# Two PSUM banks for each half of a memory retrieval, the small attention on four, and the set-up and the keys moved, in a two-layer decoder kernel

## The chip, the cores and the metric

The kernel runs on one core of a Trainium2 chip. The metric is the device time of one execution in microseconds, taken as the median of several. Its engines are TensorE (PE, with its weight loads as PEld), VectorE (DVE), ScalarE (ACT), GpSimd (POOL) and SyncE (SP, which issues the DMAs). PSUM has eight banks, numbered 0 to 7.

## The reference

A pre-norm decoder of two layers on x of 4 rows x 256 tokens x 256, each part added to x:

```python
x = x + bitlinear_attention(ln(x))        # 16 heads of 16, ternary weights, int8 activations, causal
x = x + softmax(Q K^T)-map(ctx) of ln(x)  # the map comes from ctx alone
x = x + one_of_8_experts(ln(x))
x = x + memory_retrieval(ln(x))           # below
x = x + cross_attention(ln(x), ctx)       # keys and values from ctx alone, normalised heads
x = x + rope_attention_and_moe(ln(x))     # 32 heads; 32 experts, top 8

# memory_retrieval: 8 heads of 128, a memory of 256 rows
Q = layernorm(hidden) @ Wq.T; K, V from layernorm(memory)
for _ in range(3):
    scores = einsum('bhsd,hnd->bhsn', xi, K) * beta
    xi = einsum('bhsn,hnd->bhsd', entmax15(scores), V)
out = xi @ Wo.T
```

`entmax15(x)` is square(clip(x/2 - tau, 0)), where tau makes the squares sum to one; the kernel finds tau by five iterations.

## The kernel before

Phase A holds the first layer, the memory retrieval and the cross attention, batch row by batch row; phase B (rope attention) and phase C (experts) follow and are not touched by the change.

Phase A starts with a **set-up** on every engine: SP loads ten tensors under one semaphore `loaded` (constants CST, vectors VEC, the four attention weights WF, memory MEM, its key and value weights MWKV, context CTXT, x and so on) and nine more under `loaded_late`. VectorE takes the absolute mean of WF (L448), normalises the memory (L452 to L464) and rounds the weights to ternary (L467 to L475); TensorE and ScalarE make the memory's keys MK and values MV (L976 to L992).

Then come six **turns**. A turn has up to three threads on each engine. R is the work of one row outside the retrieval: `part13` (the map of the context, ln1, quantised attention, map, expert) and `part56` (keys and values of ctx, ln5, cross attention, its projection). A and B are the two halves, of four heads each, of `part4`, the memory retrieval. The turns are: start (R = part13 of row 0), first (part4 of row 0; R = part13 of row 1), middle, twice in a loop (part4 of row b; R = part56 of row b-1, then part13 of row b+1), last (part4 of row 3; R = part56 of row 2) and end (R = part56 of row 3). On each engine a string of letters in the table `ORDER` merges the threads, one letter a step; W on TensorE is a filler, a 128x512 bf16 matmul (L1003) into a bank that is free at the time. A turn ends with a barrier at which SP clears 106 semaphores (L227).

Of a half's retrieval, each of three steps has: the **scores** of four heads, each two matmuls (L1224), VectorE's move with the maximum (L650), ScalarE's Relu into `ms` (L921); five **iterations** of tau for all heads at once (ScalarE's clip L934, VectorE's statistics L668 and update L672 to L689, GpSimd's root L436 in the first three); the **weights**: Relu (L939), then for each head TensorE's transposes (L1235), ScalarE's square into `wT` (L945), TensorE's mix with MV (L1241) and ScalarE's copy into `xi` (L950). All of a half's PSUM work is in one bank, 6 or 7:

```python
# PE, scores of head j            # PE, weights of head j
if j == 0: ...                    if j:
else:                                 pe.wait_ge(sem["mx_sb"], k)
    pe.wait_ge(sem["sc_sb"],      # transposes into bank 6 + half
               s * HH + j)        # then the mix into the same bank
```

The **small attention** (`attend`, 16 heads of 16 in four groups of four) runs in R: scores of a pair of heads (L1104) into banks 0 and 1 or 2 and 3, VectorE's maximum (L513), the queries turned with the maximum in them (L1087, bank 4; ScalarE's copy L825), transposed scores less the maximum (L1054) into banks 0 to 3, ScalarE's exponential (L832), the weighted sum (L1072, bank 5).

Of the kernel before, what the change touches and what calls it, by code (L numbers as in the profile page):

```python
# [8 lines left out]
ALU = mybir.AluOpType  # L9
# [3 lines left out]
P = 128  # L13
# [30 lines left out]
def columns(table):  # L44
    at, out = 0, {}
    for name, n in table:
# [18 lines left out]
        "WWRWWRWWWWWWWWRRWWWRWWWWWWRRWWWRRWRRRWWRRRRRRWWRRRRRRWWRRWWWWRRWWRRWWWWRWWRRWWWRWWWWWWWWWWWWWWWRWWWR"  # L65
        "WWWWWWWWWWWWWWRWWWRRWWWRWWWR"
    ),
    "first pe": (
        "WWWWWWWWWWWWWWWWWWWWWWWWRWWRAWWWWABABABRABRWWABRABWWWWRRWWWRRWWWRWWRRWWWWRWWWWWWWWRRWWWRRRWWRWWWWWWW"
        "WRRWWWWWWRRRWWWWWWWWWWRBWRWBWWBRRBRBRBWWWBRBWWBRABWWAWWABAWWABARWAWWWARAWWWWWWAWWWWWWWAWRWWWAWWWWWWW"  # L70
        "WWWWWWWWWWWWWWWWWWRWWWWWWWWWWWWWWWWWWWWWWWWWWWWWWWWWWWWWWWWWWWWWWWWWWWWWBWWWWWWBWWWBWWWBWWBWWWBWWWBW"
        "WWBABRABARAWWABAWWABAWWARAWWWWWWWAWWWWWWARWWWWWWWWWWWWWWWWWWWWWWWWWWWWWWWWWWWWWWWWWWWWWWWWWWWWWWWWWW"
        "WWWWWWWWWWWWWWWWWWWWWWWWWWWWWWWWWBRWWWWWWWBABWWWABABAWWABABABAWWA"
    ),
    "first pool": (
        "ARRBABBAABRBABAARBBABAA"
    ),
    "first dve": (
        "AARARRRRRRRRRABABABAABBABBABABARBRBBRBBBARBAABBRBBABAABRBBABBBRBABABBBAARAAAAAAAAAAAABRRBBRBBBRBBBRR"
        "ABRABBRABBBAAABAABBABBABAABAABABBABBAABBABRBBAARAAAAAARAAAAARRBBRBBBBBBBRARBABRBABBBAAABAABBABBABAAB"  # L80
        "AAABBABBAABAAABBABBAABAAAAAAAAARRRAA"
    ),
    "first act": (
        "RRBAAABABABRABRABRBARBBBBRRAABBRBBAARRBBBBARRBBABBAARBBBBRBRRAABARABRBARBARABABRABAAAABAABAABARAABBA"
        "BBAABBBBRAAAABBBBAABBABBABBBBAABAABBAABAABBABAAABRAARABAABAABABBABBAABBBBAAAABBBBAAAABRBBBAAAABAAAAB"
        "BBABAAABABABAABABABA"
    ),
    "middle pe": (
        "WWWWWWWWWWWWWWWWWWWWWWWWWRAWWWABABABWWWWWWWWWABWWWWWWWABWWWWAWWWWWWWWWWWWWWWWWWWWWWBWWWWWWWWWWWWWWWW"
        "WWWWWWWWWWWWWWRWWWWWWWWWWWWRWWWWWWWWWWWWWWWWWWWWWWWWWWWWWWWWWWWWWWWWWWWWWWRRWWWRARWWARARARARAWWARWAW"  # L90
        "WARRARARBRAWWWBWWBRBWWBRBWWBRBWWBRRBRRBWWWWWWBWRRWWRRWWWWWWWWRWWWWRAWWWWWWWWARAWWWRAWWAWWWAWWAWWWAWW"
        "WAWWWWWWWWARRWWWAWRBWWWWWARWBWWBWWWBWWBWWWBWWBRBRBWWWRBRRRWBRRRBWRRRRRRWWWWWRWWRWRWWWWRRRWWWWRRWWWWR"
        "RWWRRWWWWRWWWWRAWWWWWWARWWWRAWWWAWWABWAWRBRBABABRBRBRBRAR"
    ),
    "middle pool": (
# [1774 lines left out]
```

## Time and profile before

| | |
|---|---|
| median of 3 runs | 2204.91 us (2204.32 to 2212.14) |
| profiled execution, its own time | 2209.13 us |
| its span, mean granted TensorE clock | 2207.3 us, 0.919 |
| busy: PE, DVE, ACT, POOL | 1914.9, 1277.0, 982.5, 308.5 us |
| phase A | 0 to 1337 us |
| phases B and C | 1337 to 2207 us |

The busy time is that of all instructions of an engine, fillers included, so that a busy TensorE is not a TensorE at work on the result. The profiled execution is one more execution, not one of the three runs. Within a turn no engine is full, so a busy share tells little; the order of time and what each instruction waited for tell more.

### The profile page before, as it was taken

The page shows a single profiled execution, that of the slowest core. Times are in us where ns is not written, and L with a number is a line of the kernel's source. Part 1 is how long each engine was busy: PE and PEld are TensorE (multiplying, and loading weights), DVE is VectorE, ACT ScalarE, POOL GpSimd, SP SyncE. Part 2 cuts the span into 40 slices and gives each one's busy share as a digit, 9 for nine tenths or more (in the row PEclk, how much of TensorE's full clock was granted, in tenths as well). Part 3 has the DMA queues.
Part 4 walks back from the last instruction along what each step waited for, and adds up shares of the span by engine and source line. Part 5 has one row for each costly group of instructions (what it writes and reads, how often), then busy time and mean ns, then how long its engine had stood idle before and what let it go on. Part 6 is the DMA issues. An engine that isn't in the chain of part 4 may idle for free. (4 is left out here: it accounts for less than half of the span.)

```text
span 2207.3 us, 27514 instructions
## 1 busy us (share of the span) xinstructions
PE 1914.9 (87%) x9013; PEld 1201.8 (54%) x9013; DVE 1277.0 (58%) x3690; ACT 982.5 (45%) x2487; POOL 308.5 (14%) x235
## 2 busy tenths in 40 slices
PE   3888887887887888988978786999999988999997
PEld 2444554454555445454544444777777764555554
DVE  3246764777855777748667436877777742223223
ACT  2226766367761587625677022555554531101110
POOL 1001110312102211113111202221212200000000
PEclk9787999989878899699899978999999997999999
DMA  4000000000000000000000004000000001222222
GB/s 184 1 1 1 1 1 1 1 1 1 1 1 1 0 1 1 1 1 1 1 1 1 0 1 172 1 1 1 1 1 1 1 30 64 84 94 72 83 87 99
DMA packets 15162, 54.94 MB, mean 25 GB/s; under 512 B 2197, under 2 KB 2453, under 8 KB 13113
## 3 DMA queue, kind: packets, MB, share of 16 engines
q1 hardware_dynamic: 15032, 53.33, 6.7%
q8 instruction: 67, 1.10, 0.2%
q14 instruction: 63, 0.51, 0.1%
HBM read 52.13 MB, written 1.20 MB: 24 GB/s over the span
## 5 line engine op out<-in xcount | busy, mean ns | idle before, releaser
L1003 PE MATMUL PS<-IDB 128*128 128x512 bf16 x1545 | 409.6, 407 | 53.7 <-SPq L227 30.9
L934 ACT ACTIVATE mcl<-ms,nt 128x256 f32<-128x256 f32 x768 | 327.7, 498 | 79.6 <-DVE nt L689 36.4
L668 DVE BATCH_NORM_STATS2 bst<-mcl 128x6 f32<-128x512 f32 x384 | 258.8, 698 | 89.0 <-ACT mcl L934 80.0
L1003 PEld LDWEIGHTS PS<-IDB 128*128 128x128 bf16 x1545 | 156.8, 103 | 233.4 <-issue 85.1
L436 POOL TENSOR_TENSOR mroot<-mS,CST 128x8 f32<-128x8 f32 x72 | 117.8, 1637 | 585.6 <-DVEq L674 585.6
L1682 DVE TENSOR_TENSOR AC<-PS,WB 128x512 f32<-128x512 f32 x64 | 44.3, 692 | 249.7 <-PE PS L1767 249.7
L1445 ACT ACTIVATE fp<-fp,fn 128x128 f32<-128x128 f32 (+1 forms) x256 | 114.4, 447 | 138.4 <-DVE fn L1406 137.6
L1720 ACT ACTIVATE SG<-PS 128x512 f32<-128x512 f32 x66 | 39.4, 597 | 305.3 <-PE PS L1760 305.3
L1241 PE MATMUL PS<-wT,MV 128*128 128x256 f32 x384 | 114.9, 429 | 22.2 <-ACT wT L945 21.5
L1361 POOL TENSOR_TENSOR QR<-T 128x512 f32<-128x512 f32 x64 | 81.2, 1269 | 320.0 <-DVE T L1379 320.0
L1224 PE MATMUL PS<-MK,xi 128*128 128x256 f32 x384 | 105.3, 402 | 23.3 <-ACT ms L921 19.4
L1760 PE MATMUL PS<-HT,CW 128*128 128x512 f32 x256 | 115.9, 595 | 9.8 <-SPq L227 9.8
L396 POOL TENSOR_TENSOR rs_a<-ve_a,CST 128x2 f32<-128x2 f32 (+1 forms) x44 | 75.1, 1709 | 336.4 <-DVEq L485 336.4
L1487 PE MATMUL PS<-HT,BWQ 128*128 128x512 f32 x256 | 120.4, 592 | 0.5 <-DVE T L1379 0.5
L1509 PE MATMUL PS<-BWO,OT 128*128 128x256 f32 x512 | 115.2, 379 | 0.0
L1767 PE MATMUL PS<-HT,CW 128*128 128x512 f32 x256 | 115.1, 592 | 0.0
L1775 PE MATMUL PS<-CW,AC 128*128 128x256 f32 x512 | 114.4, 379 | 0.0
L1775 PEld LDWEIGHTS PS<-CW,AC 128*128 128x128 f32 x512 | 97.3, 190 | 23.5 <-issue 11.5
L1241 PEld LDWEIGHTS PS<-wT,MV 128*128 128x128 f32 x384 | 74.2, 208 | 59.4 <-ACT wT L945 45.8
L921 ACT ACTIVATE ms<-PS,mnb 128x256 f32<-128x256 f32 x192 | 79.5, 471 | 57.3 <-DVE mnb L650 56.9
L1406 DVE CUSTOM_DVE_ANT_0 fp<-PS,causal 128x128 f32<-128x128 f32 (+1 forms) x256 | 81.2, 354 | 41.1 <-PE PS L1530 38.9
L1530 PE MATMUL PS<-KR,QR 128*128 128x128 f32 (+1 forms) x512 | 104.9, 328 | 0.0
(296 smaller groups left out, 3205.6 us busy)
## 6 DMA issues: line engine op xcount, KB each, us to landing
WB<-scratch SPq DMA_DIRECT2D x35, 512.0 KB, 4.0
CW<-in_cw SPq DMA_DIRECT2D x35, 384.0 KB, 3.1
BWQ<-in_bwq SPq DMA_DIRECT2D x4, 1024.0 KB, 11.3
BWO<-in_bwo SPq DMA_DIRECT2D x4, 1024.0 KB, 13.2
VEC<-in_vec SPq DMA_DIRECT2D x1, 1477.0 KB, 7.1
ms<-in_wf SPq DMA_DIRECT2D x1, 1024.0 KB, 8.5
xi<-in_mwkv SPq DMA_DIRECT2D x1, 1024.0 KB, 11.1
X<-in_x SPq DMA_DIRECT2D x1, 1024.0 KB, 12.8
```

The lines of the kernel that those rows point to most:

```text
L436: nc.gpsimd.tensor_tensor(mroot[:, own], mS2[:, own], cst("half")[:, 0:UH], ALU.pow).then_inc(sem["root"], 1)
L668: V.bn_stats(bst[:, h0 + j], pair.rearrange("p t n -> p n t")).then_inc(sem["sq"], 1)
L934: ins = A.activation(mcl[:, half, k % 2, t], ms[:, u], ACT.Relu, bias=nt[:, u:u + 1])
L1003: mm(PS[:, spare["bank"], :], IDB[:], IDB[:].unsqueeze(1).to_broadcast([P, 4, P]), start=True, stop=True, skip_group_check=True)
L1224: ins = mm(PS[:, 6 + half, t * MN:(t + 1) * MN], xi[:, h0 + j, t * P:(t + 1) * P], MK[:, h0 + j], start=True, stop=True, skip_group_check= ...
L1241: ins = mm(PS[:, 6 + half, 0:S], MV[:, n, h * MD:(h + 1) * MD], wT[:, half, n], start=(n == 0), stop=(n == MN // P - 1))
L1445: ins = A.activation(fp[:, n % 5, at:at + w], fp[:, n % 5, at:at + w], ACT.Exp, bias=fn[:, n % 5, qt:qt + 1], scale=-1.0, accum_out=fsum[: ...
L1487: ins = mm(bank, w, HT[:, cc, half * TH:(half + 1) * TH], start=(cc == 0), stop=(cc == CD - 1))
L1509: ins = mm(bank[:, 0:D], OT[:, i % 2, h, t * P:(t + 1) * P], BWO[:, i // 2, h], start=(h == 0), stop=(h == REP - 1))
L1760: ins = mm(PS[:, half, :], wg[:, cc], HT[:, cc, half * 512:half * 512 + 512], start=(cc == 0), stop=(cc == CD - 1))
L1767: ins = mm(PS[:, 2 + half, :], wu[:, cc], HT[:, cc, half * 512:half * 512 + 512], start=(cc == 0), stop=(cc == CD - 1))
L1775: ins = mm(PS[:, 4 + t // 2, (t % 2) * D:(t % 2 + 1) * D], AC[:, k % 2, t * P:(t + 1) * P], parts(w)[2], start=fresh and t % 2 == 0, stop= ...
```

## The change

- A half has two banks, 6 and 4 or 7 and 5 (`HALF_BANKS`). Scores alternate between them and wait for the Relu of the head before the last; both pairs of queries (`mq`) are projected without a wait between. Of the weights, transposes go to the first bank and the mix to the second, the transposes of head j+1 are issued ahead of the mix of head j, and the squares go to `mcl`, of which there are two a half, in place of `wT`.
- Banks 4 and 5 are then taken in memory turns. There the small attention is `attend_narrow`, on banks 0 to 3: scores in 0 and 1, scores less the maximum in 2 and 3, turned queries in 0, the sum in 2. Start and end keep `attend`. Fillers in memory turns run only while a half has a bank to spare: emitted ones go from 334 to 191 (first), 292 to 166 (a middle turn), 365 to 245 (last); 81 to 54 in the start, 181 to 112 in the end.
- The update of tau waits only for what it needs and has points at which other work may go between; an iteration without root has three dependent instructions for four.
- The set-up is made of threads of the start turn: R is part13 of row 0, A the map of the context and then the memory's preparation, B the quantisation of the weights. Loads have semaphores by group (ctx, x, wf, mem, gate, late); WF is the ninth load.
- The keys and values of ctx are a generator of their own, `kv`, at the end of R: in the first turn for row 0, in a middle turn for row b, in the last for row 3. `part56` begins with ln5. At a turn's end 111 semaphores are cleared.
- All strings of `ORDER` are new.

The core of the diff:

```diff
-            loads = [(CST, a["const"]), (VEC, a["vec"]), (WF, a["wf"]), (MEM, a["mem"]), (MWKV, a["mwkv"]),
-                     (CTXT, a["ctxt"]), (XWQ, a["xwq"]), (X, a["x"]), (MASK, a["mask"]), (IDB, a["identb"])]
+            HALF_BANKS = ((6, 4), (7, 5))
+            ctx_loads = [(IDB[:], a["identb"]), (CTXT[:, 0:1], a["ctxt"][:, 0:1]), (XWQ[:], a["xwq"]), (VEC[:, few_of], a["vec"][:, few_of]),
+                         (CST[:, ident_of], a["const"][:, ident_of]), (CST[:, rest_of], a["const"][:, rest_of])]
+            x_loads = [(RA.xb[:], a["x"][:, 0:QT]), (MASK[:], a["mask"])]
+            wf_loads = [(WF, a["wf"])]
+            mem_loads = [(MEM[:], a["mem"]), (VEC[:, many_of], a["vec"][:, many_of]), (MWKV, a["mwkv"])]
...
-                alone("start", part13(0))
-                turn("first", 0, part13(1))
+                turn("start", dict(zip("RAB", start)))
+                eng.wait_ge(loaded_late, 16 * len(late_loads))
+                with_memory("first", 0, in_turn(part13(1), kv(0, s1)))
                 with eng.Fori(1, B - 1) as b:
-                    turn("middle", b, both_parts(part56(b - 1), part13(b + 1)))
-                turn("last", B - 1, part56(B - 2))
-                alone("end", part56(B - 1))
+                    with_memory("middle", b, in_turn(part56(b - 1), part13(b + 1), kv(b, s1)))
+                with_memory("last", B - 1, in_turn(part56(B - 2), kv(B - 1, s5)))
+                turn("end", {"R": part56(B - 1, True)})
...
 # DVE, an iteration without root
-                                ch(V.reciprocal(of(mt[:, 1]), mean))
-                                ch(V.scalar_tensor_tensor(of(mt[:, 2]), spread, 1.0, of(mt[:, 1]), ALU.subtract, ALU.mult))
-                                ch(V.scalar_tensor_tensor(of(mt[:, 2]), mean, float(MN), of(mt[:, 2]), ALU.mult, ALU.add))
+                                share = ch.put(V.reciprocal(of(mt[:, 1]), mean))
+                                base = ch.put(V.scalar_tensor_tensor(of(mt[:, 0]), mean, -0.5, of(nt), ALU.mult, ALU.add))
+                                yield "step"
+                                ch.need(share)
+                                step = ch.put(V.scalar_tensor_tensor(of(mt[:, 2]), spread, 1.0, of(mt[:, 1]), ALU.subtract, ALU.mult))
...
 # ACT, the weights of a half
+                        for j in range(HH + 1):
+                            k = s * HH + j
+                            if j < HH:
+                                yield f"w{s}.{j}"
+                                act.wait_ge(sem["w_ps"], k + 1)
+                                A.activation(flat(mcl[:, half, k % 2]), PS[:, HALF_BANKS[half][0], :],
+                                             ACT.Square).then_inc(sem["w_sb"], 1)
+                            if j + 2 < HH:
+                                yield "weights"
+                                weights(j + 2)
+                            if j:
+                                yield "state"
+                                act.wait_ge(sem["mx_ps"], k)
+                                A.activation(xi[:, h0 + j - 1], PS[:, HALF_BANKS[half][1], 0:S], ACT.Copy).then_inc(sem["mx_sb"], 1)
...
 # PE, attend_narrow, group g
+                            if i == 0:
+                                pe.wait_ge(sem["q_sb"], g + 1)
+                                if g:
+                                    pe.wait_ge(sem["av_sb"], g)
+                            else:
+                                pe.wait_ge(sem["s_exp"], 2 * g + 1)
+                            less_maximum(sem, g, i, causal, dca, 2)
+                            if g + 1 < GR:
+                                yield f"{step}{g + 1}.{i} scores"
+                                if i == 1:
+                                    pe.wait_ge(sem["s_max"], 2 * (g + 1) + 1)
+                                scores(sem, g + 1, i, causal, 0)
+                        yield f"{step}{g} sum"
...
 # PE, part4
-                            else:
-                                pe.wait_ge(sem["sc_sb"], s * HH + j)
+                            if j >= 2:
+                                pe.wait_ge(sem["sc_sb"], s * HH + j - 1)
                             for t in range(QT):
-                                ins = mm(PS[:, 6 + half, t * MN:(t + 1) * MN], xi[:, h0 + j, t * P:(t + 1) * P],
+                                ins = mm(PS[:, banks[j % 2], t * MN:(t + 1) * MN], xi[:, h0 + j, t * P:(t + 1) * P],
...
+                            pe.wait_ge(sem["w_sb"], k + 1)
+                            if j + 1 < HH:
+                                pe.wait_ge(sem["r_ready"], QT * (k + 2))
+                                turn_weights(k + 1)
+                                yield "mix"
                             if j:
                                 pe.wait_ge(sem["mx_sb"], k)
```

How the orders move, at three places. First TensorE at the head of the program, before (L976 is the total of the weights' sum, L979 to L992 make MK and MV, L1126 to L1135 the map of the context, L1019 turns the quantised x, L1145 is the qkv projection):

```order
L976 MATMUL PS<-qsum,CST 128x4
L979 MATMUL PS<-CST,MEM 128x128 x2
L985 MATMUL PS<-mnT,xi 128x256 x8
L992 MATMUL PS<-xi,mnT 128x512 x4
L1003 MATMUL PS<-IDB 128x512 x2
L1126 MATMUL PS<-cT,XWQ 128x256 x2
```

and now (L1168 is the filler, L1140 the total, L1189 turns x, L1352 begins the map, L1383 and L1386 are qkv):

```order
L1168 MATMUL PS<-IDB 128x512 x8
L1140 MATMUL PS<-qsum,CST 128x4
L1189 MATMUL PS<-IDB,x 128x128 x4
L1352 MATMUL PS<-CTXT,XWQ 128x256 x2
L1168 MATMUL PS<-IDB 128x512 x8
L1383 MATMUL PS<-WQ,x8T 128x512 x2
L1386 MATMUL PS<-WQ,x8T 128x256 x2
```

The qkv projection stands ahead of all but the first two matmuls of the map, and ahead of the memory's keys and values.

Second, TensorE in the first turn's last retrieval step, before (scores L1224, transposes L1235, mix L1241; L1181, L1188 and L1035 with FB are R's):

```order
L1224 MATMUL PS<-MK,xi 128x256 x2
L1003 MATMUL PS<-IDB 128x512 x7
L1224 MATMUL PS<-MK,xi 128x256 x2
L1003 MATMUL PS<-IDB 128x512 x6
L1224 MATMUL PS<-MK,xi 128x256 x2
L1188 MATMUL PS<-CST,HB 128x128 x8
L1003 MATMUL PS<-IDB 128x512 x91
L1235 MATMUL PS<-CST,ms 128x128 x4
L1035 MATMUL PS<-FB,HB 128x256 x8
L1003 MATMUL PS<-IDB 128x512 x7
L1241 MATMUL PS<-wT,MV 128x256 x2
L1235 MATMUL PS<-CST,ms 128x128 x8
```

and now (scores L1476, transposes L1462, mix L1498):

```order
L1476 MATMUL PS<-MK,xi 128x256 x4
L1168 MATMUL PS<-IDB 128x512 x5
L1476 MATMUL PS<-MK,xi 128x256 x2
L1168 MATMUL PS<-IDB 128x512 x2
L1476 MATMUL PS<-MK,xi 128x256 x2
L1168 MATMUL PS<-IDB 128x512 x98
L1462 MATMUL PS<-CST,ms 128x128 x4
L1168 MATMUL PS<-IDB 128x512 x7
L1462 MATMUL PS<-CST,ms 128x128 x4
L1498 MATMUL PS<-mcl,MV 128x256 x2
```

The first two heads' scores stand together, and a second head's transposes ahead of the first head's mix; R has nothing left here.

Third, TensorE in a group of the first turn's small attention, before (L1104 and L1108 scores, L1087 turned queries, L1054 and L1058 scores less the maximum):

```order
L1087 MATMUL PS<-CST,qp 128x128 x2
L1003 MATMUL PS<-IDB 128x512 x4
L1104 MATMUL PS<-qT,kT 128x256 x2
L1104 MATMUL PS<-qT,kT 128x128 x2
L1108 MATMUL PS<-IDB,MASK 128x2x128 x2
L1003 MATMUL PS<-IDB 128x512 x8
L1104 MATMUL PS<-qT,kT 128x256 x2
```

and now (L1228 turned queries, L1238 and L1242 scores, L1217 and L1221 less the maximum, L1251 the sum):

```order
L1228 MATMUL PS<-CST,qp 128x128 x2
L1238 MATMUL PS<-qT,kT 128x256 x2
L1238 MATMUL PS<-qT,kT 128x128 x2
L1242 MATMUL PS<-IDB,MASK 128x2x128 x2
L1217 MATMUL PS<-kT,qT 128x128 x2
L1217 MATMUL PS<-kT,qT 128x256 x2
L1221 MATMUL PS<-MASK,IDB 128x2x128 x2
L1238 MATMUL PS<-qT,kT 128x256 x2
```

No filler stands inside the group, and pairs of scores and of scores less the maximum alternate.

## Rows read from the trace of the kernel before

**Rows 1.** The page's busy times, and its group of fillers (busy, mean ns, idle before).

```profile
PE 1914.9 (87%) x9013; PEld 1201.8 (54%) x9013; DVE 1277.0 (58%) x3690; ACT 982.5 (45%) x2487; POOL 308.5 (14%) x235
...
L1003 PE MATMUL PS<-IDB 128*128 128x512 bf16 x1545 | 409.6, 407 | 53.7 <-SPq L227 30.9
```

**Rows 2.** Turns (start, first, middle, last, end): us, busy PE PEld DVE ACT POOL, clock.

```profile
0.00:139.70 139.70, 88.54 (x453) 48.46 (x453) 41.99 (x110) 27.80 (x56) 9.18 (x20) 0.85 0.19 73
139.70:388.10 248.40, 210.34 (x1034) 126.14 (x1034) 160.39 (x479) 160.06 (x381) 34.40 (x26) 0.91 0.00 1
388.10:679.20 291.10, 248.14 (x1290) 146.16 (x1290) 202.34 (x580) 173.49 (x405) 52.10 (x36) 0.88 0.00 1
...
972.60:1230.00 257.40, 214.74 (x1019) 123.08 (x1019) 172.25 (x494) 156.20 (x365) 49.26 (x31) 0.90 0.00 1
1230.00:1337.00 107.00, 84.75 (x479) 42.63 (x479) 42.94 (x101) 15.27 (x24) 17.71 (x10) 0.83 0.00 1
```

**Rows 3.** The start: WF's load (KB, us to landing); then time order (start, us).

```profile
ms<-in_wf SPq DMA_DIRECT2D x1, 1024.0 KB, 8.5
...
18.39 2.29 DVE L448 TENSOR_REDUCE qsum<-ms 128x4 f32<-128x2048 f32 x1 [18.39 <-DMA IDB<-in_identb]
...
27.29 0.16 DVE L467 TENSOR_SCALAR qscale<-PS 128x4 f32<-128x4 f32 x1 [0.15 <-DVE MEM L464]
...
31.17 1.23 DVE L475 TENSOR_SCALAR WQ<-ms 128x2048 bf16<-128x2048 f32 x1
...
43.89 0.43 DVE L493 BATCH_NORM_STATS2 st_a<-xb_a 128x6 f32<-128x256 f32 x1
...
52.23 1.06 PE L1145 MATMUL PS<-WQ,x8T 128*128 128x512 bf16 x2
```

**Rows 4.** The end of the start turn, in order of time.

```profile
132.81 0.43 DVE L625 COPY X<-xb_a 128x512 f32<-128x512 f32 x1
...
140.14 2.31 PE L1003 MATMUL PS<-IDB 128*128 128x512 bf16 x5 [7.89 <-SPq L227]
```

**Rows 5.** The end turn's head: busy time up to ln5, and ln5's first instruction.

```profile
1231.60:1253.60 22.00, 20.55 (x85) 8.80 (x83) 13.85 (x35) 0.00 (x0) 8.65 (x3) 0.96 0.00 1
...
1253.62 0.43 DVE L493 BATCH_NORM_STATS2 st_a<-xb_a 128x6 f32<-128x256 f32 x1
```

**Rows 6.** The first turn's last retrieval step, in order of time.

```profile
319.40 0.84 ACT L921 ACTIVATE ms<-PS,mnb 128x256 f32<-128x256 f32 x2
...
320.30 1.13 PE L1224 MATMUL PS<-MK,xi 128*128 128x256 f32 x4 [0.34 <-ACT ms L921]
...
323.17 1.13 PE L1224 MATMUL PS<-MK,xi 128*128 128x256 f32 x4 [0.45 <-ACT ms L921]
...
357.34 0.17 DVE L689 SCALAR_TENSOR_TENSOR nt<-mt,nt 128x8 f32<-128x8 f32 x1
...
358.45 0.43 DVE L625 COPY X<-xb_a 128x512 f32<-128x512 f32 x1
...
373.20 0.38 ACT L950 ACTIVATE xi<-PS 128x256 f32<-128x256 f32 x1 [0.48 <-PE PS L1241]
```

**Rows 7.** Busy time in that step's weights (columns as in rows 2).

```profile
357.30:373.60 16.30, 15.07 (x77) 10.31 (x75) 1.44 (x5) 10.92 (x25) 0.00 (x0) 1.00 0.00 1
```

**Rows 8.** Small attentions: busy time of the start's and a middle turn's; two of their instructions.

```profile
60.10:98.50 38.40, 36.63 (x246) 19.34 (x245) 8.19 (x16) 9.23 (x16) 0.00 (x0) 0.69 0.00 1
...
583.30:630.30 47.00, 44.85 (x262) 23.17 (x262) 33.10 (x90) 29.97 (x69) 6.69 (x5) 0.64 0.00 1
...
78.31 0.81 ACT L832 ACTIVATE pT<-PS 128x768 f32<-128x768 f32 x1 [1.31 <-PE PS L1108]
...
80.77 0.68 DVE L513 TENSOR_REDUCE qp<-PS 128x2 f32<-128x512 f32 x1
```

**Rows 9.** The granted clock in a middle turn (columns as in rows 2).

```profile
452.00:460.00 8.00, 3.72 (x23) 2.60 (x25) 6.65 (x18) 7.16 (x17) 0.89 (x1) 0.92 0.00 0
460.00:468.00 8.00, 8.00 (x30) 4.74 (x28) 4.19 (x9) 4.57 (x12) 0.74 (x1) 0.50 0.00 0
```

More of the change, by code:

```diff
@@ L87 @@
+        "BBAABBAABABAAABABBBBAABBBABBBBAB"
     ),
     "middle pe": (
[L89 to L92, printed above, removed]
@@ L340, in flat, with in_turn @@
                 return ap.rearrange("p a d -> p (a d)")
-            def both_parts(first, second):
-                yield from first
-                yield from second
-            def phase_a(eng, who, part13, part56, part4, filler=None):
-                def turn(kind, b, rest):
-                    merge(ORDER.get(kind + " " + who), {"R": rest, "A": part4(b, 0), "B": part4(b, 1)}, filler)
-                    turn_end(eng, who)
-                def alone(kind, rest):
-                    merge(ORDER.get(kind + " " + who), {"R": rest}, filler)
-                    turn_end(eng, who)
-                alone("start", part13(0))
-                turn("first", 0, part13(1))
+            def in_turn(*parts):
+                for part in parts:
+                    yield from part
@@ L571, in part13 @@
                     yield from quantise(xn, 0)
+                    if start:
+                        dve.wait_ge(quantised, 1)
                     for w in range(3):
@@ L869, in part13 @@
                     act.wait_ge(sem["ct_ps"], 1)
-                    A.activation(aT[:].rearrange("p c s -> p (c s)"), PS[:, 2, :], ACT.Copy).then_inc(sem["ct_sb"], 1)
+                    A.activation(aT[:].rearrange("p c s -> p (c s)"), PS[:, banks[4], :], ACT.Copy).then_inc(sem["ct_sb"], 1)
+                def part13(b, start=False):
+                    sem = s1
+                    if not start:
+                        yield from maps(MAP_BANKS)
                     yield "q8"
@@ L966, in part56, with kv @@
                                      ACT.Copy).then_inc(sem["ch_act"], 1)
-                phase_a(act, "act", part13, part56, part4)
+                def kv(b, last):
+                    yield from ()
+                act.wait_ge(ctx_loaded, 16 * len(ctx_loads))
+                act.wait_ge(set_up, 5)
+                phase_a(act, "act", (part13(0, True), in_turn(maps(START_BANKS), prepare()), nothing()), part13, part56, part4, kv)
             @block.tensor
@@ L989, in _ @@
[L989 to L998 removed]
+                pe.wait_ge(ctx_loaded, 16 * len(ctx_loads))
@@ L1000, in filler, with fill_in @@
+                spare = set()
                 def filler():
-                    if spare["bank"] is not None:
-                        mm(PS[:, spare["bank"], :], IDB[:], IDB[:].unsqueeze(1).to_broadcast([P, 4, P]), start=True, stop=True,
+                    if spare:
+                        mm(PS[:, min(spare), :], IDB[:], IDB[:].unsqueeze(1).to_broadcast([P, 4, P]), start=True, stop=True,
                            skip_group_check=True)
+                def fill_in(bank):
+                    spare.clear()
+                    if bank is not None:
+                        spare.add(bank)
@@ L1094, in attend @@
                                     if g:
-                                        spare["bank"] = 4
+                                        fill_in(4)
                                 if g + 1 < GR:
```

734 lines of the change are left out of this document (460 added, 274 removed).

## The prediction

> **What bounds the kernel now.** I read four views: the page's busy times, the busy time by turn, then the order of time inside a turn, and last the granted clock. TensorE is busy 87% of the span, but it isn't the bound of phase A: 1545 of its matmuls, 410 us, are fillers, written to a bank that nobody reads [rows 1]. By turn [rows 2] the start takes 139.7 us, the first turn 248.4, the two middle turns some 291 each, the last 257.4, the end 107.0; phases B and C, the other 870 us, are not touched. In a middle turn VectorE works 202 of 291 us and ScalarE 173: neither is full, and both serve three threads. So what sets these turns is a chain of short hand-overs, and the reader should see it in the last step of the first turn, where thread R has nearly run out (its last copy is at 358.45) [rows 6]: one half's scores stand 2.9 us apart (320.30, 323.17), while ScalarE's part of a head is 0.84 us, VectorE's about the same and TensorE's 1.13. Each score waits for ScalarE to have emptied the one bank of the half (0.45 us idle, released by L921). The start is another chain: VectorE does nothing until 18.39, when the last load of the first group has landed, and the first qkv matmul is at 52.23 [rows 3].
>
> **Start: set-up as threads.** The chain to the first qkv matmul needs WF, the absolute mean, the quantised weights and the quantised x. WF is now the ninth load, with some 1.8 MB up to and including it, against 2.9 MB in three loads that had landed 8.5 us after the third was issued [rows 3]. I put its landing at 9.5 us; 7.5 if bytes decide and 11 if the issues do. Then, one after another on VectorE: the sum 2.3; the quantisation of the weights, 27.29 to 32.40, 5.1; and from the first layer's statistics to the first qkv matmul, 43.89 to 52.23, 8.3, of which some 2.2 (the statistics) now lie before WF's landing [rows 3]. That gives 9.5 + 2.3 + 5.1 + 6.1 = 23.0 for 52.2, or -29. The memory's normalisation (20.68 to 27.29 on VectorE, 6.6 us with its waits) and the maps are now threads beside the attention, where VectorE and ScalarE are busy for 8.2 and 9.2 of 38.4 us [rows 8]; I charge 3 for what of them gets in the way. Were that cover gone, all 6.6 and some of ScalarE's copies would be charged. **-26**, bounds -20 and -30.
>
> **End: keys and values a turn ahead.** The end turn begins at 1230.0 [rows 2], and ln5 only at 1253.62, behind the keys and values [rows 5]. They leave this turn; some 1.5 us for the copies at its head stay: **-22**. The same work (13.85 us of VectorE, 8.65 of POOL in that stretch) is added to the end of R in the first turn, and moves to the end of R in the middle and last turns, which had it at their heads. In the last turn it waits until the cross attention is done with its keys. In the first turn R ended 29 us before the turn did [rows 2, 6], so the room is there, but VectorE goes from 160 to some 174 of 248 us [rows 2]; I take 6 us off that turn's gain.
>
> **Memory turns: two banks a half.** A head's scores now wait for the copy of the head before the last. By [rows 6] the 2.9 us become what the busiest engine needs, with VectorE and ScalarE shared by the two halves: 1.2 to 1.7. With four heads in a half, and half of the gaps already filled by the other half or R, I take -4 a step; -3 if R fills them, -5.5 if none is. Weights: from the last step length (357.34) to the last mixed copy (373.20 + 0.38) it took 16.2 us, in which ScalarE is busy 10.9 and TensorE 15.1, fillers among it [rows 6, 7]. Two banks, transposes a head ahead of the mix, and squares that don't wait for the copy make ScalarE the limit there: 10.9 and one hand-over in and out, some 12.2. So -4; bounds -3 and -6. The shorter updates take one instruction out of the chain of two of five iterations (about 0.2 us by 0.17 us a small instruction and its hand-over) and let other work go between: -1 a turn. mq of both pairs without a wait: -2 a turn. Three steps: 3 x 8 + 1 + 2 = -27 a turn; -21 in the first. Together 21 + 27 + 27 + 27, **-102**, bounds -72 and -140.
>
> **Small attention on four banks.** In these turns it loses the two banks that it had to overlap one group with the next. Alone, a group takes 38.4 / 4 = 9.6 us with TensorE busy 36.6 of 38.4 [rows 8]. On four banks TensorE may stand still for the two maxima (0.68 each) and the two exponentials (0.81 each) of a group and four crossings of some 0.4 [rows 6, 8]: 4.6 us a group at most, 18 an attention; at least nothing, where the next group's scores fill it as the diff has them. What hides it is slack: R alone would take the end turn without its keys (107 - 23 = 84) and the start from its statistics (140 - 44 = 96) and 22 of keys, about 200 us of a middle turn of 264. I take 0, with +18 twice in each middle turn as the far bound.
>
> **Fillers.** A middle turn has 166 for 292, since they now run only where a bank is spare; none stand inside the small attention. The half clock is no stranger there: the stretch 583.3 to 630.3, a causal attention of a middle turn, ran at a mean of 0.64 with TensorE busy 44.85 of 47.0 us [rows 8], and the clock fell to 0.50 also right behind a stretch in which TensorE was busy 3.72 of 8 us [rows 9]. As the chains there are made of VectorE and ScalarE, I take nothing.
>
> **Turn ends.** 132.81 + 0.43 to 140.14 is 6.9 us for 106 semaphores [rows 4]; five more cost about 0.3 in each of six turns: **+2**.
>
> **Sum.** -26 - 22 - 102 + 2 = -148. The profiled execution took 2209.1 us, so 2061 for it; it lies 4 above the median of the runs, 2204.9, so I forecast **2057** for that. Own range, from the bounds and a quarter of the attention's: 2012 to 2110.
>
> **The rivals.**
> *A. R isn't hidden.* If VectorE and ScalarE already do R's work in those gaps, a shorter hand-over only moves R's work to another place. For it: a middle turn is 43 us longer than the first, and its VectorE works 42 us more [rows 2]. Against it: in the first turn VectorE is idle for 88 us. Then only the last step of a turn, where R is silent, gains its 8, with 2 at the head: -40 for the four, -26 - 22 + 2 beside it: 2204.9 - 86 = 2119. Chance 0.13.
> *B. The halves mesh.* With two banks each half always has something ready, and a middle turn falls to 246 us, where VectorE would be at 82%. -45 a turn: -180 - 26 - 22 + 2 = -226, 1979. For it: nothing on any engine is full. Against it: the iterations, 34 us from the last scores to the last step length [rows 6], are chains of their own. Chance 0.09.
> *C. The two halves already cover each other* and the change doesn't do what it says in the turns: only start and end count, -46: 2159. For it: of a score's idle time much is filled by the other half's iterations. Against it: [rows 6], where that half is iterating too and the gap stands. Chance 0.07.
> *D. Slower: the narrow attention becomes R's chain and the bound of the middle turns.* Each of its four hand-overs a group (4.6 us, above) also queues behind one or two retrieval instructions on VectorE or ScalarE (0.4 to 0.7 us each [rows 6, 8]), 4.4 more; 9 a group, 36 an attention, four attentions in the two middle turns: +144 for the 54 that they gained. 2204.9 + 144 - 26 - 22 - 48 + 2 = 2255. It decides from 94 / 16 = 5.9 us a group. For it: TensorE would idle in short pieces just where fillers are taken out; [rows 9] shows the clock at half after such a stretch. Against it: 200 of 264 us of R. Chance 0.05.
> The Trainium skill, "TensorE: Matmul & The Clock Gate", section "A second HAM failure mode: psum-queue depth-cycling", says of a kernel that cycles through PSUM banks that TensorE idles briefly between its groups, often enough to swing its clock between its two levels and lose throughput. That speaks against this change and is rival D's side; by it the time would be 2255 and not 2057. The trace agrees as far as 452 to 468 goes [rows 9], and disagrees where the clock is low with TensorE busy [rows 8].
>
> **How the numbers follow.** The forecast has 0.66, the rivals 0.13, 0.09, 0.07 and 0.05. The range, 1990 to 2130, holds the forecast's own range, all of rival A, and a part of B; C, D and the rest of B are left out. A measurement of this kernel can tell about 0.5%, 11 us, from no change. All cases but D are faster by more than that; with something for what I overlook: faster 0.93, same 0.02, slower 0.05.
>
> **What would show it.** Right: the first qkv matmul near 23 us; the end turn near 85; in the last step of the first turn, scores of a half under 2 us apart and the weights in 12 to 13; first turn near 227, middle near 264 to 266, last near 230. Wrong: scores that wait for VectorE's maximum or ScalarE's copy as long as before (C); middle turns over 280 with VectorE's idle time as it was (A); small attentions of over 60 us in a middle turn, PE released by its maximum and exponential (D); a first qkv matmul after 30, which would make WF's landing or VectorE's order the step that failed.

## The result, and the profile after

The changed kernel takes 2032.76 us (median of 4 runs, 2030.16 to 2033.84) against 2208.52 for the kernel before in the runs beside it: a ratio of 0.9202, with a 95% interval of 0.9175 to 0.9228. That is 176 us less, where 148 were forecast; 2032.8 lies inside the range of 1990 to 2130, 24 us under the forecast.

The page's busy times and its group of fillers now read as follows [rows 1]:

```profile
span 2031.0 us, 26172 instructions
...
PE 1768.3 (87%) x8402; PEld 1153.5 (57%) x8402; DVE 1240.8 (61%) x3690; ACT 976.4 (48%) x2487; POOL 308.0 (15%) x233
...
L1168 PE MATMUL PS<-IDB 128*128 128x512 bf16 x934 | 256.1, 420 | 45.0 <-SPq L251 24.6 <-issue 12.4 <-DMA CST<-in_const 5.5
```

TensorE's share is the same 87%, with 611 fillers fewer: the share said nothing of the bound. Busy time by turn, columns as in [rows 2], start, first, both middle turns, last, end:

```profile
0.00:119.50 119.50, 87.22 (x426) 49.09 (x426) 41.79 (x110) 26.37 (x56) 9.20 (x18) 0.80 0.23 88
119.50:345.40 225.90, 178.44 (x897) 113.34 (x897) 165.63 (x514) 157.68 (x381) 43.65 (x30) 0.86 0.00 1
345.40:603.50 258.10, 220.40 (x1164) 138.54 (x1164) 192.31 (x580) 172.92 (x405) 51.83 (x36) 0.86 0.00 1
603.50:854.90 251.40, 209.34 (x1164) 133.51 (x1164) 191.80 (x580) 172.59 (x405) 51.83 (x36) 0.90 0.00 1
854.90:1075.20 220.30, 182.09 (x899) 112.22 (x899) 165.06 (x494) 154.46 (x365) 49.09 (x31) 0.90 0.00 1
1075.20:1161.00 85.80, 67.16 (x404) 35.83 (x404) 29.08 (x66) 15.60 (x24) 9.26 (x9) 0.78 0.00 1
```

The whole gain stands in this table; phases B and C take their 870 us as before.

| turn | before | after | measured | forecast |
|---|---|---|---|---|
| start | 139.7 | 119.5 | -20 | -26 |
| first | 248.4 | 225.9 | -22 | -21 |
| middle | 291.1 | 258.1 | -33 | -27 |
| middle | 293.4 | 251.4 | -42 | -27 |
| last | 257.4 | 220.3 | -37 | -27 |
| end | 107.0 | 85.8 | -21 | -22 |

The forecast has 2 us more for the six turn ends beside this column.

The head of the start in order of time (start, us) answers to [rows 3]:

```profile
10.70 2.29 DVE L505 TENSOR_REDUCE qsum<-ms 128x4 f32<-128x2048 f32 x1 [10.70 <-DMA ms<-in_wf]
12.90 0.42 DVE L568 BATCH_NORM_STATS2 st_a<-xb_a 128x6 f32<-128x256 f32 x1
...
14.98 3.57 DVE L514 TENSOR_SCALAR ms<-ms,qrec 128x512 f32<-128x512 f32 x4
...
15.28 1.09 POOL L419 MEMSET kp<- 128x1024 f32 x1
...
24.87 1.23 DVE L521 TENSOR_SCALAR WQ<-ms 128x2048 bf16<-128x2048 f32 x1
...
24.88 3.46 PE L1168 MATMUL PS<-IDB 128*128 128x512 bf16 x8
...
28.18 0.60 PE L1383 MATMUL PS<-WQ,x8T 128*128 128x512 bf16 x2
...
112.02 0.43 DVE L711 COPY X<-xb_a 128x512 f32<-128x512 f32 x1
```

WF has landed at 10.7. The statistics of x come behind its sum and not ahead of it, the four quantisations take 3.57 us, GpSimd clearing tensors beside them, and the qkv projection stands behind eight fillers while its weights are ready at 26.1. From there to the last copy it is 84.3 us, for 81.0 before.

The first turn's last retrieval step, in order of time, and the busy time of its weights (columns as in rows 2), answers to [rows 6, 7]:

```profile
283.10 1.13 PE L1476 MATMUL PS<-MK,xi 128*128 128x256 f32 x4
...
284.62 1.13 PE L1476 MATMUL PS<-MK,xi 128*128 128x256 f32 x4
...
319.45 0.17 DVE L785 SCALAR_TENSOR_TENSOR nt<-mt 128x8 f32<-128x8 f32 x1
...
330.00 0.38 ACT L1106 ACTIVATE xi<-PS 128x256 f32<-128x256 f32 x1 [0.48 <-PE PS L1498]
```

```profile
319.40:330.50 11.10, 9.70 (x54) 7.67 (x53) 3.00 (x9) 8.93 (x23) 0.00 (x0) 1.00 0.00 1
```

A half's last two scores are 1.5 us apart for 2.9, with no wait named, and the weights take 10.9 us from the last step length (319.45) to the end of the last copy (330.38), for 16.2.

### The profile page after: what moved, and what is told of

Same layout as the page of the kernel before. It is cut to its first block and busy times, and to the rows that moved or that the text cites. A ratio compares the mean times of both kernels' runs of the same rounds, so it can differ in the third digit from the quotient of the medians.

```text
span 2031.0 us, 26172 instructions
## 1 busy us (share of the span) xinstructions
PE 1768.3 (87%) x8402; PEld 1153.5 (57%) x8402; DVE 1240.8 (61%) x3690; ACT 976.4 (48%) x2487; POOL 308.0 (15%) x233
## 5 line engine op out<-in xcount | busy, mean ns | idle before, releaser
L1168 PE MATMUL PS<-IDB 128*128 128x512 bf16 x934 | 256.1, 420 | 45.0 <-SPq L251 24.6
L1168 PEld LDWEIGHTS PS<-IDB 128*128 128x128 bf16 x934 | 97.2, 106 | 164.4 <-issue 81.4
L1498 PE MATMUL PS<-mcl,MV 128*128 128x256 f32 x384 | 101.7, 395 | 12.5 <-ACT xi L1106 11.7
L1670 DVE CUSTOM_DVE_ANT_0 fp<-PS,causal 128x128 f32<-128x128 f32 (+1 forms) x256 | 81.2, 355 | 41.8 <-PE PS L1794 39.6
L1217 PE MATMUL PS<-kT,qT 16*128 16x256 f32 (+1 forms) x512 | 88.2, 493 | 20.1 <-ACT kT L993 13.1
L1773 PEld LDWEIGHTS PS<-BWO,OT 128*128 128x128 f32 x512 | 97.2, 190 | 13.2
L1476 PE MATMUL PS<-MK,xi 128*128 128x256 f32 x384 | 94.9, 387 | 8.0 <-ACT ms L1073 5.1
```

What stands on the lines that cost most here:

```text
L1168: mm(PS[:, min(spare), :], IDB[:], IDB[:].unsqueeze(1).to_broadcast([P, 4, P]), start=True, stop=True, skip_group_check=True)
L1498: ins = mm(PS[:, banks[1], 0:S], MV[:, n, h * MD:(h + 1) * MD], mcl[:, half, k % 2, n], start=(n == 0), stop=(n == MN // P - 1))
L1773: ins = mm(bank[:, 0:D], OT[:, i % 2, h, t * P:(t + 1) * P], BWO[:, i // 2, h], start=(h == 0), stop=(h == REP - 1))
```

## The experiments

What had to be found out was the 33 us by which the memory turns gained more than forecast (135 for 102). The theory was the forecast's own, chains of hand-overs in the halves; the rivals were R and its new place, the new order tables, the loosened updates, and the clock. Every kernel below ran once, but for the last, which ran four times; the clock of a row is TensorE's granted one, as a share of the full one.

**The halves alone, and R alone.** Four kernels leave one part out of the two middle turns, each with its kernel's own order (the letters of a thread that isn't there do nothing):

```diff
-                    with_memory("middle", b, in_turn(part56(b - 1), part13(b + 1), kv(b, s1)))
+                    with_memory("middle", b, iter((0,)))                                  # halves alone
+                    turn("middle", {"R": in_turn(...), "A": iter((0,)), "B": iter((0,))})  # R alone
```

> The changed kernel without thread R in the two middle turns (it leaves out the cross attention of rows 0 and 1, and the first layer and the keys of rows 2 and 3; two tensors that R would fill are set to zero at the head). What stands is the two halves of a retrieval with two banks each. Theory (the halves' own chains of hand-overs set the turn, and R fits beside them): a middle turn of about 175 us, and 25 or more below the same cut of the kernel before. Rival (the gain of the middle turns comes from R and its new place, the halves cover each other with one bank too): within 10 us of the same cut of the kernel before, both about 195.

> The kernel before with the same cut: no thread R in the two middle turns. One bank a half. Theory: about 200 us a middle turn (the first turn's 248 less 46 us of R's VectorE and ScalarE work), 25 or more above the changed kernel's. Rival: about 195, within 10 of it.

> The changed kernel with R alone in the two middle turns (it leaves out the memory retrieval of rows 1 and 2). The small attentions are on four banks, with no fillers in these turns. Theory (R has slack: 84 + 96 + 22 = about 200 us, and the narrow attention adds between nothing and 18 us for each of two): 200 to 235 us. Rival D of the prediction (the narrow attention is R's chain and is dear): over 260.

> The kernel before with R alone in the two middle turns (it leaves out the memory retrieval of rows 1 and 2). Attentions on six banks. Theory: about 200 us a middle turn, from the start's and the end's lengths, and R would have 90 us of slack. The narrow attention's price is the difference of the two R-alone kernels: 0 to 36 us a turn by the theory, more by rival D.

The first middle turn of each, busy time by engine, columns as in rows 2: halves alone of the kernel before, then of the change; R alone of the kernel before, then of the change.

```profile
389.70:645.30 255.60, 168.96 (x662) 96.07 (x662) 131.04 (x393) 143.19 (x341) 31.41 (x21) 0.83 0.00 1
```

```profile
345.70:561.00 215.30, 118.69 (x522) 79.34 (x522) 122.05 (x393) 142.56 (x341) 31.41 (x21) 0.79 0.00 1
```

```profile
386.00:611.10 225.10, 181.70 (x934) 94.13 (x932) 73.63 (x187) 35.54 (x64) 20.47 (x15) 0.77 0.00 1
```

```profile
343.80:573.80 230.00, 135.29 (x642) 79.85 (x642) 73.80 (x187) 36.92 (x64) 20.56 (x15) 0.60 0.00 0
```

The second middle turns are 259.7, 218.0, 221.2 and 228.3. So the halves alone fell by 41 us a turn, for 33 and 42 of the whole turn. R alone became 6 us longer, for two small attentions on four banks and a clock of 0.60 for 0.77. Adding R to the halves costs 35 us in the kernel before (292 less 258) and 38 in the change (255 less 217): the gain isn't R's, and R as a whole, with its narrow attention and its new place, costs 3 us a turn more than before. Both theories hold for the difference, and rival D has its price: 6 us a turn where it needed some 47 (94 in the two middle turns). The levels were off, though: both kernels' halves alone were longer than I had put them, 258 and 217 for 200 and 175, and R alone took 223 before the change for some 200. VectorE is busy for 51 and 57% of these turns and ScalarE for 56 and 66%, and no other thread is in the way: they are the halves' own chains.

**The same order for both.** Next the halves alone in one simple order, a step of A and a step of B by turns on every engine, without fillers; then with one of the old waits put back into it:

```diff
+                    merge({"pe": "A", "act": "A", "pool": "A", "dve": "AAA"}[who] + "AB" * 600,
+                          {"A": part4(b, 0), "B": part4(b, 1)})
# alt_scores; b is no int in the middle turns, which are a loop
-                            if j >= 2:
+                            if j >= 2 and isinstance(b, int):
                                 pe.wait_ge(sem["sc_sb"], s * HH + j - 1)
+                            if j and not isinstance(b, int):
+                                pe.wait_ge(sem["sc_sb"], s * HH + j)
# alt_weights; ScalarE's copy then stands right behind its square
-                            if j + 1 < HH:
-                                pe.wait_ge(sem["r_ready"], QT * (k + 2))
-                                turn_weights(k + 1)
-                                yield "mix"
...
                             ins.then_inc(sem["mx_ps"], 1)
+                            if j + 1 < HH:
+                                yield "mix"
+                                pe.wait_ge(sem["mx_sb"], k + 1)
+                                pe.wait_ge(sem["r_ready"], QT * (k + 2))
+                                turn_weights(k + 1)
```

> The kernel before, middle turns with the two halves alone (R left out: cross attention of rows 0 and 1, first layer of rows 2 and 3) and in a new order, the same for all kernels of this group: on every engine one step of half A, then one of half B, no fillers. So the halves are in step by order, and nothing but the banks, the waits and the updates differs. With its own order the halves alone took 256 to 260 us, half B some 23 us behind half A in the last retrieval step. Theory (the waits for the one bank): still 245 to 260 us, 27 or more above alt_after. Rival (the new order tables, which bring the halves in step, gave what the forecast lacked): 235 or less, and within 20 of alt_after.

> The changed kernel with the same cut and the same alternating order, no fillers in the middle turns. With its own order the halves alone took 215 to 218 us. Theory: 210 to 225. Rival: as theory, but within 20 of alt_before.

> As alt_after, but in the middle turns a head's scores wait for the copy of the head before, as in the kernel before (two banks are there, but only one is in use at a time). Theory: 4 us a step, 12 a turn above alt_after (bounds 9 and 17). Rival (the two halves cover each other's waits): under 5.

> As alt_after, but the transposes of the next head wait for the copy of the mixed state of this one, and the copy follows the square at once, as in the kernel before. Theory: 4 us a step, 12 a turn above alt_after (bounds 9 and 18). Rival (ScalarE sets the weights with one bank too): under 5.

| halves alone, a middle turn | own order | by turns |
|---|---|---|
| kernel before | 255.6, 259.7 | 269.0, 270.0 |
| the change | 215.3, 218.0 | 251.3, 252.3 |
| the change, scores wait as before | | 261.8, 262.6 |
| the change, weights wait as before | | 255.7, 258.2 |

The first middle turn by turns, of the kernel before and of the change:

```profile
393.10:662.10 269.00, 86.94 (x356) 65.56 (x356) 133.57 (x393) 144.06 (x341) 31.09 (x21) 0.66 0.00 0
```

```profile
342.60:593.90 251.30, 81.92 (x356) 68.91 (x356) 122.61 (x393) 141.43 (x341) 31.12 (x21) 0.63 0.00 0
```

The levels of alt_before and alt_after are over both their ranges; the difference of 18 us is the rival's (under 20) and not the theory's (27 or more). By turns, banks, waits and updates are worth 18 us: 10 from the scores (12 forecast, 9 to 17), 5 from the weights (12 forecast, 9 to 18; the rival had under 5) and 2 or 3 that are left for the updates, the queries and what the parts do together, which no run tells apart. Neither story alone fits: putting the halves in step does nothing that can be seen for the kernel before, which is 12 us slower than in its own order; and at an order alike for both the change has less than half of its 41 us. (The steps themselves are cut finer in the change, so the two orders are alike and not the same.) The other 23 us lie in what differs between the two columns: the own orders, the fillers, and with them TensorE's clock (0.63 to 0.66 here, 0.79 to 0.83 in the own orders). That a good order does more with the second bank is the likeliest reading, and it is argued.

**One old wait in the change's own order, R and all.** alt_weights had the old wait in its first and last turns too, where order and R are the change's own, and these were 241 us each against 226 and 220. So the edit was run by itself:

> The changed kernel, whole and in its own order, where only the weights wait as before in all four memory turns: the next head's transposes for the copy of this head's mixed state, the copy right behind the square. In the kernel of the alternating group that had this edit, the first and the last turn, which kept their own order and R, were 242 and 241 us against 226 and 215 to 220. Theory (the second bank of the weights is the largest term, 16 to 26 us a memory turn and not the 12 of the forecast): 65 to 100 us in all, 2098 to 2133, the middle turns 272 to 284. Rival (12 a turn, as forecast, and R takes up the rest in the middle turns): 2070 to 2090.

It took 2110.6, 78 us more, inside the theory's range. First, middle, middle, last:

```profile
119.20:360.60 241.40, 183.28 (x897) 113.87 (x897) 165.96 (x514) 159.22 (x381) 43.64 (x30) 0.85 0.00 1
360.60:634.30 273.70, 223.35 (x1164) 139.00 (x1164) 192.11 (x580) 174.87 (x405) 51.83 (x36) 0.86 0.00 1
634.30:913.20 278.90, 224.97 (x1164) 141.31 (x1164) 192.17 (x580) 175.07 (x405) 51.83 (x36) 0.84 0.00 1
913.20:1153.40 240.20, 190.41 (x899) 113.23 (x899) 164.99 (x494) 155.86 (x365) 49.09 (x31) 0.88 0.00 1
```

15, 16, 28 and 20 us a turn; VectorE's and ScalarE's busy time are within 3 us of the change's. Of the 28 some 6 are not the weights': that turn's causal small attention took 40.6 us at a clock of 0.71, and in the change 34.3 at 0.90 (below). In the first turn half of it lies in the last step's weights, 18.9 us from the last step length to the end of the last copy for 10.9, and half in the two steps before:

```profile
326.60 0.17 DVE L785 SCALAR_TENSOR_TENSOR nt<-mt 128x8 f32<-128x8 f32 x1
...
345.12 0.38 ACT L1104 ACTIVATE xi<-PS 128x256 f32<-128x256 f32 x1 [0.57 <-PE PS L1490]
```

The weights' second bank is the largest term that was measured, 15 to 21 us a turn.

**The old update.**

```diff
-                                share = ch.put(V.reciprocal(of(mt[:, 1]), mean))
-                                base = ch.put(V.scalar_tensor_tensor(of(mt[:, 0]), mean, -0.5, of(nt), ALU.mult, ALU.add))
-                                yield "step"
-                                ch.need(share)
...
+                                ch(V.reciprocal(of(mt[:, 1]), mean))
+                                ch(V.scalar_tensor_tensor(of(mt[:, 2]), spread, 1.0, of(mt[:, 1]), ALU.subtract, ALU.mult))
+                                ch(V.scalar_tensor_tensor(of(mt[:, 2]), mean, float(MN), of(mt[:, 2]), ALU.mult, ALU.add))
...
+                            yield "step"
```

> The changed kernel with the update of tau as before: each instruction waits for the one ahead of it, four dependent ones in an iteration without root; other work has the same places to go between, and the order is unchanged. Theory: 1 us a memory turn, 4 in all (the alternating kernels leave 2 a turn for it): 2034 to 2045. Rival (VectorE's freedom to put other work between the small instructions is where the 31 us came from that the forecast lacked in the memory turns): 5 to 10 us a turn, 2053 to 2073.

2073.7: 41 us more, just over the top of the rival's range. The first turn and a middle one:

```profile
119.70:351.60 231.90, 178.26 (x897) 112.06 (x897) 171.27 (x514) 158.13 (x381) 43.48 (x30) 0.87 0.00 1
351.60:617.10 265.50, 226.38 (x1164) 139.65 (x1164) 199.21 (x580) 174.03 (x405) 51.91 (x36) 0.83 0.00 1
```

The four memory turns are 6, 7, 18 and 9 us longer; of the 18 some 8 are again the clock in the causal small attention (42.0 us at 0.68 for 34.3 at 0.90), so 6 to 10 a turn are the update's. VectorE's instructions are as many as after (514, 580), and added one by one they are as long (217 us in the middle turn for 216), but they keep it busy 5.6 and 6.9 us longer: small instructions that each wait for the one ahead overlap less. These two turns lost about as much, 6 and 7 us.

**No fillers in the memory turns.**

```diff
-                    spare.add(banks[1])
...
-                        spare.add(banks[0])
```

> The changed kernel without any fillers in the four memory turns (start and end keep theirs). Theory (VectorE's and ScalarE's chains set these turns, a half TensorE clock costs little): each memory turn within 8 us of 226, 258, 251 and 220. Rival (the clock sets part of it; the alternating kernels, without fillers, ran at 0.63 to 0.66 and were 35 us a turn slower than the change's own order): 15 to 30 us more in each, 2093 to 2150 in all.

2057.8, 25 us more; first, middle, middle, last:

```profile
116.60:345.80 229.20, 143.57 (x706) 99.61 (x706) 165.47 (x514) 157.91 (x381) 43.66 (x30) 0.75 0.00 1
345.80:613.80 268.00, 198.91 (x998) 134.58 (x998) 191.76 (x580) 173.54 (x405) 51.82 (x36) 0.74 0.00 1
613.80:883.00 269.20, 198.23 (x998) 134.53 (x998) 191.67 (x580) 173.71 (x405) 51.83 (x36) 0.74 0.00 1
883.00:1104.60 221.60, 133.40 (x654) 95.85 (x654) 164.94 (x494) 154.58 (x365) 49.09 (x31) 0.75 0.00 1
```

The theory holds for the first and the last turn (3 and 1 us) and fails for the middle ones (10 and 18); the rival's 15 to 30 in each is wrong for three of four.

**Where the clock counts.** Much of what the middle turns lost lies in one stretch, the causal small attention of R (part13's). In the change the same 243 matmuls, 28 of them fillers, took 41.9 us in the first middle turn and 34.3 in the second, with TensorE busy for nearly all of that time, at 0.67 and 0.90 of the full clock. Without fillers the stretch took 46.5 us at 0.50, in both turns:

```profile
461.60:503.50 41.90, 40.95 (x243) 21.00 (x244) 29.39 (x83) 29.69 (x69) 8.17 (x5) 0.67 0.00 1
720.20:754.50 34.30, 32.00 (x243) 17.26 (x244) 29.15 (x83) 29.34 (x69) 8.17 (x5) 0.90 0.01 1
```

```profile
466.20:512.70 46.50, 40.73 (x215) 21.91 (x216) 29.95 (x85) 30.83 (x70) 8.17 (x5) 0.50 0.00 1
```

That is 5 and 12 of the 10 and 18 us. So TensorE sets the length of this stretch, and it is where the change's two middle turns, 258.1 and 251.4, part; a middle turn of another kernel has to be compared at the same clock there.

**A start in another order.**

```diff
-        "BRBARRRBBAAAARR... (dve)    "RAABRR" (pool)    "WWWWWWWWBRAWWWWWWWWRAWWW... (pe)
+        "RBBARRRBBAAAARR... (dve)    "ARABRR" (pool)    "WWWWWWWWBWWWWWWWWRARAWWW... (pe)
```

> The changed kernel with three steps of the start turn in another order: VectorE takes the statistics of x ahead of the sum over WF, GpSimd clears the three padded tensors of the cross attention ahead of its first root, and the eight fillers that stand ahead of the qkv projection go behind the total of the weights' sum. In the changed kernel the statistics (12.90 to 14.42) wait behind WF's sum, the four quantisations took 3.57 us beside GpSimd's clearing where they took 2.06 before, and the qkv projection stood behind fillers until 28.18 with its weights ready at 26.1. Theory: first qkv matmul near 23, the start turn 4 to 6 us shorter, 2027 to 2029. Rival (the start turn is set by what follows, the maps and the memory's preparation): under 1.5 us.

2031.22 us (2026.86 to 2040.94, 4 runs), ratio 0.9206 (0.9170 to 0.9242). Its start in order of time, and by turn the start and the two middle turns:

```profile
14.76 1.68 DVE L514 TENSOR_SCALAR ms<-ms,qrec 128x512 f32<-128x512 f32 x4
...
24.03 1.03 PE L1383 MATMUL PS<-WQ,x8T 128*128 128x512 bf16 x2 [1.98 <-DVE WQ L521]
```

```profile
0.00:114.40 114.40, 85.17 (x426) 47.34 (x426) 39.96 (x110) 26.81 (x56) 8.42 (x18) 0.76 0.24 92
...
343.20:592.80 249.60, 210.93 (x1164) 134.57 (x1164) 191.66 (x580) 172.68 (x405) 51.84 (x36) 0.90 0.00 1
592.80:855.20 262.40, 223.03 (x1164) 139.70 (x1164) 192.00 (x580) 173.46 (x405) 51.83 (x36) 0.84 0.00 1
```

The start turn is 5.1 us shorter, as the theory had it, and the projection waits for nothing but its weights. The total doesn't show it: the two middle turns, the same code as in the change, were 249.6 and 262.4 here for 258.1 and 251.4. Again the small attention parts them: it begins 114.7 and 118.0 us into its turn and ends at 149.2 and 162.0.

```profile
457.90:492.40 34.50, 32.13 (x243) 17.26 (x244) 29.21 (x83) 29.36 (x69) 8.17 (x5) 0.90 0.01 1
710.80:754.80 44.00, 43.95 (x243) 22.03 (x244) 29.32 (x83) 30.09 (x69) 8.17 (x5) 0.61 0.00 1
```

It is a better start that this measurement can't tell from the change as a whole.

## Why the prediction was right, point by point

- **The bound.** Right: chains of hand-overs in the halves, TensorE's share over the span no sign of anything. The halves alone carry the gain of a middle turn, 41 us, with VectorE half idle. In one stretch of a middle turn, the causal small attention, it is TensorE all the same.
- **The start, -26, came to -20.** WF landed at 10.7 (9.5 taken, 11 the far bound), and three steps of the sum failed: VectorE's statistics were not ahead of WF's landing but behind WF's sum, the four quantisations took 3.57 for 2.06, and eight fillers stood before the projection. With these three mended it came at 24.0, against the 23.0 of the sum, though WF landed at 11.4 there. For the 3 us charged for the memory's preparation, the stretch behind the projection took 3.3 more, whatever the cause. VectorE's new order has WF's sum ahead of the statistics; the sum of the prediction had them the other way round.
- **The end, -22, came to -21**, and the first turn took the keys in for the 6 charged: its VectorE time rose by 5 us, and it gained 22 for the 21 forecast.
- **Scores, -12 a turn,** measured 10 by the alternating order in two turns without R.
- **Weights, -12 a turn: the term that was mis-sized.** Measured 5 in the alternating order, 15 to 21 in the change's own. I sized it by the last step of the first turn, as 16.2 us going to what ScalarE needs, 12.2; it went to 10.9, and in the order made for it the old wait makes it 18.9. What I took as fixed, the order, was made anew with the banks. Without R, the kernel before runs the halves staggered: the second half's last step length of step 2 comes 27 us behind the first's (157.0 and 130.3 us into the turn), and the first score of the last step 23 us behind. The change runs them 6 us apart in step 2 (127.6 and 121.6), and 10 in the last scores; of the kernel before and of the change, alone:

```profile
539.74 1.10 PE L1226 MATMUL PS<-MK,xi 128*128 128x256 f32 x4 [0.17 <-ACT xi L952]
...
562.84 1.10 PE L1226 MATMUL PS<-MK,xi 128*128 128x256 f32 x4 [0.56 <-ACT xi L952]
```

```profile
480.40 1.89 PE L1478 MATMUL PS<-MK,xi 128*128 128x256 f32 x8
...
489.97 1.97 PE L1478 MATMUL PS<-MK,xi 128*128 128x256 f32 x8 [0.57 <-ACT xi L1108]
```

  The turn ends with the second half, so 14 of the 41 us are this distance; another 15 are the first two steps (63 and 69 us from first score to first score, then 58 and 59), and 11 the second half's last step with what follows it (82 us, then 71). That a half with one bank wants the stagger, to have its weights pass beside the other's iterations, is argued; shown is that the halves by turns are no gain for the kernel before (269 us for 258), without fillers and at a clock of 0.66 for 0.80 to 0.83.
- **Updates, -1 a turn: also mis-sized.** At most 2 or 3 in the alternating order, 6 to 10 in the change's own. I counted the instruction that leaves the chain, and not the six or seven us a turn of VectorE's time that come free when independent small instructions overlap.
- **Queries, -2 a turn,** were not put back by themselves, so this term stays unmeasured. **Turn ends, +2,** came to 1.5: from the last instruction ahead of a barrier to the first behind it, the six take 41.8 us before and 43.3 after.
- **Small attention, 0 (0 to 18 each):** R alone became 6 us longer a middle turn, and adding R to the halves 3 us dearer, all of R's changes and the clock included: right, and inside the bounds. On four banks the causal one takes 41.9 us at a clock of 0.67; on six it took 42.5 at 0.64.
- **Fillers, nothing.** The sum came out, but its reason fails in one place: in the causal small attention of a middle turn the chain is TensorE's, and the clock sets its length, 34.3 us to 46.5. Nor is it bare of fillers, as the prediction has it: 28 of them stand in that stretch of the change. Taking them all away costs 10 to 18 us in a middle turn. That the second middle turn ran at 0.90 there, where the kernel before had 0.64 in both, is some 8 us of the 33 that the forecast lacked, and luck: in e7_start it was the first turn that had it, in e2_weights_wait and e4_old_update neither.
- **The bounds** of the memory turns, -72 and -140, aren't what their terms give, -78 and -144; the measured -135 lies inside either.
- **The rivals.** A and C fell with the first group: what the waits gave didn't turn into R's work, and the halves didn't cover each other. D needed 5.9 us a group of the attention; 3 us a turn over eight groups is under half a us. B had the right picture, halves that mesh, and a middle turn of 246 for the 251 and 258 measured; the truth lies between it and the forecast. The Trainium skill's warning ("TensorE: Matmul & The Clock Gate", section "A second HAM failure mode: psum-queue depth-cycling") that cycling through banks lets the clock swing and lose throughput isn't borne out as a net loss here: the memory turns' mean clock went from 0.88 to 0.91 down to 0.86 to 0.90, and each still became 22 to 42 us shorter. That a low clock costs time where TensorE is the limit, the causal attention does show.

The parts don't add up to one sum: put back one at a time into the change's own order, the old weights cost 78 us over the memory turns and the old updates 41, together some 119 of the 135 that these turns gained (14 of the 119 are the clock in one small attention each), and the scores some 10 a turn more. In these runs an order made for short waits loses more to one long wait than a plain order does. Open: how much of the 23 us between 18 (by turns) and 41 (own orders) is the order itself and how much the clock; an alternating order with fillers wasn't tried. Open too: why the same code gets 0.90 of the clock in one middle turn and 0.61 in the next. Nor were the old scores in the change's own order, since that order can't run with them: it would wait for itself.

## What to carry to other kernels

Read the chain of every thread, and how far apart the threads are when the last step begins: the turn pays the last one's lag in full, and an order may be able to close it once the waits are short. Price an edit in the order that will run: leave out one thread for each bound (halves alone, rest alone), put back one old wait at a time, and compare stretches at the same granted clock before a difference is given to the edit. And when a wait is shortened, count also the engine time that comes free where small dependent instructions stop waiting one by one.

## What was not expected of the hardware

- GpSimd's clearing of 128x1024 tensors slowed VectorE beside it: four 128x512 instructions took 3.57 us, against 2.06 before and 1.68 with the clearing done by then (e7_start). It was slowed too: two such clearings took 1.09 and 1.23 us there, and 0.95 each in e7_start.
- A middle turn varies with TensorE's granted clock although TensorE isn't the bound of most of it: 249.6 and 251.4 us at 0.90, 258.1 at 0.86, 262.4 at 0.84 and 268 to 269 at 0.74 (no fillers), with VectorE's and ScalarE's busy time within about 1 us throughout. Most of that arises in one stretch, the causal small attention: 34.3 and 34.5 us at 0.90, 41.9 at 0.67, 44.0 at 0.61 and 46.5 at 0.50. In the first and last turn 0.75 for 0.86 and 0.90 cost 3 and 1 us.
